# Twenty-four weight pairs spaced evenly over six token tiles, their casts cut in two, and query normalisers moved among the value groups

## What was changed

The pairs' places go from a table for each tile to one evenly spaced list. Numbered through tiles 2 to 7 (12 places each in tiles 2 to 4, then 8 each), the pairs stood at 1, 4, 7, 10, 13, 15, ... 54, 56 and now stand at 1, 3, 5, 8, 10, 12, ... 52, 55. By tile this is 5, 5, 5, 4, 3, 2 pairs in place of 4, 5, 5, 3, 4, 3. Each pair's quarters are cast in two groups: the two that are operands in the scratch `w_tmp` at its place, the two that go into the output buffer one place later, and only those wait for the store that empties the buffer. DVE's differences come two places behind the pair's place where it was one, POOL's sums one place behind where it was none. The normalisers of tokens 256 and up move between tiles (2, 2, 2, 1 in tiles 4 to 7; it was 2, 1, 2, 2), and in tile 4 they stand among the V groups where they stood behind the last Q group; their query loads are issued at the start of tile 4.

```diff
-PAIR_AFTER = {2: (1, 4, 7, 10), 3: (1, 3, 6, 8, 10), 4: (1, 3, 6, 8, 10),
-              5: (1, 3, 6), 6: (0, 2, 4, 6), 7: (0, 2, 4)}
+PAIR_AT = tuple(1 + (47 * k) // 20 for k in range(24))
-NORM_IN = {4: (0, 1), 5: (2,), 6: (3, 4), 7: (5, 6)}
+NORM_IN = {4: (0, 1), 5: (2, 3), 6: (4, 5), 7: (6,)}
-def pair_at(t, n):
-    if n not in PAIR_AFTER.get(t, ()):
-        return None
-    return sum(len(PAIR_AFTER[u]) for u in range(2, t)) + PAIR_AFTER[t].index(n)
+def pair_at(t, n, lag=0):
+    at = 12 * (min(t, TPS + 1) - 2) + 8 * max(t - TPS - 1, 0) + n - lag
+    return PAIR_AT.index(at) if at in PAIR_AT else None
 # SP
-                for g in {5: (0, 1), 6: (2,), 7: (3,)}.get(t, ()):
+                if t == TPS:
+                    for g in range(CPT):
+                        load_q(g)
+                for g in {5: (0, 1), 6: (2, 3)}.get(t, ()):
                     transpose_q(g)
                     load_q(g + CPT)
-                for n in range(12):
-                    k = pair_at(t, n)
-                    if k is not None:
-                        if k + 2 < NBLK:
-                            load_pair(k + 2)
-                        store_pair(k)
+                for n in range(12 if t <= TPS else 8):
+                    k = pair_at(t, n, 1)
+                    if k is not None and k + 2 < NBLK:
+                        load_pair(k + 2)
+                    if pair_at(t, n, 3) is not None:
+                        store_pair(pair_at(t, n, 3))
-                    if t == TPS and n == 6:
-                        for g in range(CPT):
-                            load_q(g)
 # DVE, tiles 2 to 7
-                    if pair_at(t, c - 1) is not None:
-                        pair_sums(pair_at(t, c - 1))
+                    pair_sums(pair_at(t, c, 2))
...
+                for c in range(CPT):
+                    for g, step in norms[2 * c:2 * c + 2]:
+                        normalise(g, step)
+                    pair_sums(pair_at(t, CPT + c, 2))
+                if t <= TPS:
                     for c in range(CPT):
                         q_fin(t, c)
...
+                        pair_sums(pair_at(t, 2 * CPT + c, 2))
                     cast_xt(t + 3, 0)
                     cast_xt(t + 3, 1)
-                    for g, step in norms:
-                        normalise(g, step)
 # ACT
+            def pair_casts(t, n):
+                k = pair_at(t, n, 1)
+                if k is not None:
+                    a11, a22, a12, a21 = w_quarters(k)
+                    if k >= 2:
+                        e.wait_ge(d_wbf[k % 2], 16 * (k // 2))
+                    elif k == 0:
+                        e.wait_ge(*w_cast(22))
+                    e.activation(a11, quarter(k, 0, 0), AF.Copy)
+                    e.activation(a22, quarter(k, 1, 1), AF.Copy).then_inc(act_pair, 1)
+                k = pair_at(t, n)
+                if k is not None:
+                    a11, a22, a12, a21 = w_quarters(k)
+                    e.wait_ge(*pair_there(k, 0))
+                    e.wait_ge(*pair_there(k, 1))
+                    if k >= 2:
+                        e.wait_ge(pool_pair, k - 1)
+                        e.wait_ge(dve_pair, k - 1)
+                    e.activation(a21, quarter(k, 1, 0), AF.Copy)
+                    e.activation(a12, quarter(k, 0, 1), AF.Copy)
 # POOL, tiles 2 to 7
-                    if pair_at(t, c) is not None:
-                        pair_sums(pair_at(t, c))
+                    pair_sums(pair_at(t, c, 1))
```

More of the change, by code:

```diff
@@ L963, in pair_sums @@
             def pair_sums(k):
+                if k is None:
+                    return
                 a11, a22, a12, a21 = w_quarters(k)
@@ L1181, in vector_program @@
                             kvt_fin(0)
-                        if pair_at(t, 2 * CPT + c - 1) is not None:
-                            pair_sums(pair_at(t, 2 * CPT + c - 1))
+                        pair_sums(pair_at(t, 2 * CPT + c, 2))
                     cast_xt(t + 3, 0)
                     cast_xt(t + 3, 1)
-                    for g, step in norms:
-                        normalise(g, step)
             out_sum(0, 0)
@@ L1394, in scalar_program @@
                         store_q(t - 1, 3)
-                    if pair_at(t, c) is not None:
-                        pair_casts(pair_at(t, c))
+                    pair_casts(t, c)
                 for c in range(CPT):
@@ L1400, in scalar_program @@
                         a_fin(0, CPT * (t - TPS) + c)
-                    if pair_at(t, CPT + c) is not None:
-                        pair_casts(pair_at(t, CPT + c))
+                    pair_casts(t, CPT + c)
                 if t <= TPS:
@@ L1407, in scalar_program @@
                             s_fin(0)
-                        if pair_at(t, 2 * CPT + c) is not None:
-                            pair_casts(pair_at(t, 2 * CPT + c))
+                        pair_casts(t, 2 * CPT + c)
             q_exp(5, 0)
@@ L1526, in gpsimd_program @@
                         ksum_fin(t // TPS)
-                    if pair_at(t, c) is not None:
-                        pair_sums(pair_at(t, c))
-                for n in range(CPT, 3 * CPT):
-                    if pair_at(t, n) is not None:
-                        pair_sums(pair_at(t, n))
+                    pair_sums(pair_at(t, c, 1))
+                for n in range(CPT, 3 * CPT if t <= TPS else 2 * CPT):
+                    pair_sums(pair_at(t, n, 1))
             for c in range(CPS):
```

## What the kernel has to compute

```python
q, k, v = x @ Wq.T, x @ Wk.T, x @ Wv.T            # 16 heads of 64
q, k = elu(q) + 1, elu(k) + 1
KV = einsum('bshd,bshe->bhde', k, v)
z  = einsum('bshd,bhd->bsh', q, k.sum(axis=1))    # the query normaliser
x  = layernorm(x + (q @ KV / (z + EPS)) @ Wo.T)
h  = silu(x @ (w_gate/127).T) * (x @ (w_up/127).T)  # int32 weights
x  = layernorm(x + h @ (w_down/127).T)
```

## Baseline

| | |
|---|---|
| time, median of 3 runs | 1432.34 us (1429.05 to 1540.79) |
| profiled execution | 1429.91 us |
| its span on the slowest core | 1428.4 us (the eight cores: 1420.2 to 1428.4) |
| PE busy | 1382.8 us (97%) |
| DVE busy | 1046.6 us (73%) |
| ACT, POOL busy | 477.8 us (33%), 567.6 us (40%) |
| HBM read, written | 195.04 MB, 57.67 MB |

### One profiled run, no edit

How to read it: one execution, slowest core, us unless ns; L and a number is a source line. 1 busy time by engine, 2 the same in 40 slices (tenths; PEclk the granted TensorE clock), 3 DMA queues, 4 the chain that set the end, 5 groups by cost and what they waited for, 6 DMA issues and landing times.

```text
span 1428.4 us, 21302 instructions; the slowest of 8 cores (1420.2 to 1428.4 us)
## 1 busy us (share of the span) xinstructions
PE 1382.8 (97%) x6434; PEld 629.3 (44%) x6564; DVE 1046.6 (73%) x1402; ACT 477.8 (33%) x725; POOL 567.6 (40%) x442
## 2 busy tenths in 40 slices
PE   6999989899999999999999999999999999999998
PEld 2444434344444444444444444444444444444443
DVE  2746755989778989766789886768988675777533
ACT  4424545453325554000454500035551002454200
POOL 2715644566017777100555520035553002444200
PEclk9999999999999999999999999999999999999999
DMA  9977798875996875683474447445453842444111
GB/s 288 316 246 237 223 288 248 267 259 169 227 299 198 288 241 185 219 211 105 162 243 153 140 163 182 153 141 170 174 169 130 192 133 101 175 153 155 47 68 67
DMA packets 133648, 270.89 MB, mean 190 GB/s; under 512 B 74912, under 2 KB 74912, under 8 KB 133408
## 3 DMA queue, kind: packets, MB, share of 16 engines
q1 hardware_dynamic: 128928, 261.13, 58.4%
q10 hardware_dynamic: 4608, 8.39, 1.8%
HBM read 195.04 MB, written 57.67 MB: 177 GB/s over the span
## 4 chain that ended last, share of the span: by engine, by line
PE 86%; DVE 5%; DMA 3%; issue 3%; POOL 1%; ACT 1%; SPq 0%; DVEq 0%; POOLq 0%; ACTq 0%
PE ps L703 39%; PE ps L737 22%; PE ps L628 14%; PE ps L694 7%; DMA w_stage<-wk 1%; DMA scr_gu<-wbf_a 1%; PE ps L757 1%; PE ps L791 1%; DVE texp L901 1%; PE ps L655 1%; PE ps L748 1%; DVE prod L942 1%; DVE z_f L949 0%; ACT texp L1269 0%; DMA ln1T<-ln_bf 0%
## 5 line engine op out<-in xcount | busy, mean ns | idle before, releaser
L703 PE MATMUL ps<-ln1T,ring_a 128*128 128x512 bf16 x992 | 239.0, 379 | 1.7
L1333 ACT ACTIVATE snap_g<-ps 128x512 f32<-128x512 f32 x144 | 85.8, 597 | 410.4 <-PE ps L703 410.4
L1505 POOL TENSOR_TENSOR stats<-stats,consts 128x1 f32<-128x1 f32 x64 | 35.4, 553 | 439.0 <-DVE stats L977 429.9
L703 PE MATMUL ps<-ln_sum,ring_a 128*128 128x512 bf16 x762 | 186.3, 379 | 4.1 <-DVE ln1T L1023 1.9
L737 PE MATMUL ps<-wd_sb,h_a 128*128 128x512 bf16 x731 | 164.8, 379 | 0.7
L737 PE MATMUL ps<-wd_sb,h_b 128*128 128x512 bf16 x727 | 164.6, 379 | 0.9
L703 PEld LDWEIGHTS ps<-ln1T,ring_a 128*128 128x128 bf16 x1024 | 99.9, 98 | 121.3 <-issue 1.4
L703 PE MATMUL ps<-ln1T,ring_b 128*128 128x512 bf16 x512 | 121.0, 379 | 0.0
L703 PEld LDWEIGHTS ps<-ln_sum,ring_a 128*128 128x128 bf16 x768 | 73.6, 97 | 98.6 <-issue 13.7
L1496 POOL TENSOR_TENSOR snap_g<-snap_g 128x512 f32<-128x512 f32 x48 | 60.8, 1267 | 140.2 <-ACT snap_g L1333 140.2
L1333 ACT ACTIVATE snap_u<-ps 128x512 f32<-128x512 f32 x144 | 83.7, 597 | 96.5 <-PE ps L703 51.2
(11 more groups left out here) (113 smaller groups left out, 2126.1 us busy)
## 6 DMA issues: line engine op xcount, KB each, us to landing
ring_a<-scr_gu SPq DMA_DIRECT2D x64, 896.0 KB, 5.5
ring_b<-scr_gu SPq DMA_DIRECT2D x32, 896.0 KB, 5.3
x_f<-x SPq DMA_DIRECT2D x32, 512.0 KB, 4.9
out<-outb SPq DMA_DIRECT2D x31, 512.0 KB, 2.9
wst<-wgi SPq DMA_DIRECT2D x24, 512.0 KB, 7.1
wst_w<-wdi SPq DMA_DIRECT2D x24, 512.0 KB, 6.3
scr_gu<-wbf_a SPq DMA_DIRECT2D x12, 896.0 KB, 5.5
scr_gu<-wbf_b SPq DMA_DIRECT2D x12, 896.0 KB, 6.6
```

Source lines behind the costliest of these rows:

```text
L703: mm = e.matmul(out, ring(n)[:, W_PART[i], j * 128:(j + 1) * 128], ln_operand(i, j), start=(j == 0 and not add), stop=(j == 3), skip_group ...
L1333: e.activation(snaps(b)[:, i, :], bank, AF.Copy).then_inc(act_snap, 1)
L1505: e.tensor_tensor(st[:, 15:16], st[:, 14:15], consts[:, 1:2], ALU.pow).then_inc(pool_rstd, 1)
```

## Expected

PE, 97% busy, was taken to bound the kernel, so only its stalls and lost clock could be won back. The terms 8 + 4 + 1 - 2 gave about 11 us of 1432, so 1421 us, likely range 1411 to 1431 us.

## Measured

Change in run time: +0.87%.

The changed kernel takes 1443.29 us (median of 4 runs, 1439.78 to 1445.21); the kernel before, beside it, 1431.09 us (4 runs). The ratio is 1.0087 (95% interval 1.0069 to 1.0105): about 12 us slower, where 11 us faster was forecast. (Ratios leave out executions in which one die ran at a lower clock; medians do not.)

The account below looks back on a forecast made before the run.

Parts of the forecast that it names:

- 8 us for the normalisers: At 250 to 261 us, DVE runs tile 4's two normalisers ahead of tile 5's first K results; hole and clock, about 8 us, should go.
- 4 us for the casts: At 177 us, ACT waits for a pair store's buffer; of about 11 us in all, under half, 4 us, is won.
- 1 us late in the stage: Tile 7 has a pair and a normaliser less on DVE, which may save 1 of 4.7 us of PE's later waits.
- 2 us for fuller tiles: Tile 5 gets a pair and a normaliser more; 2 us taken off for a new wait there.
- The step that failed: Pair buffer: as many places as before from DVE's sums to its rewriting; only the first two casts escape the wait; 4 us gain.
- The 13 us of free DVE time: Among tile 4's V groups, where the normalisers move, DVE was said to have 13 us of 25 free.
- The late waits: PE's later waits, 4.7 us, of which less DVE work in tile 7 may save 1 us.
- The strongest way to end slower: Fuller tiles 4 and 5 make DVE late for K results; several 2 to 4 us waits with low clock; about 1440 us.
- 19 us of holes and low clock: Between 175 and 275 us, PE's idle holes and lowered clock in three of four windows; some 19 us at most to win.

## Looking back

### Why the prediction was wrong

The prediction was 1421 us (1411 to 1431), from 8 us for the normalisers, 4 us for the casts, 1 us late in the stage, less 2 us for fuller tiles. Measured were 1443.29 us, 0.87% (0.69 to 1.05%) above the kernel before: one term of the sum was a loss of about 12 us, and the gains did not come.

**The main cause is the order in which SP issues transfers.** In the changed kernel the store of a finished weight pair stands behind a load that waits for the next pair's casts, wherever two pairs are two groups apart. With the two swapped, and everything else of the change kept, the ratio to the kernel before is 1.0002 (0.9985 to 1.0020); with that order alone put into the kernel before, it is 1.028 (1.026 to 1.030). In the trace a store whose sums were done at 247.6 us was issued at 254.96 us, and ACT waited 70.8 us in 16 waits for emptied buffers, where it had waited 13.4 us in 5. The exponentials and V results stand behind those waits in ACT's order, and PE behind them.

**The step that failed** was the claim that the buffer has as many places as before from DVE's sums to its rewriting, with a gain of 4 us on top. It counted places in the programs of DVE and ACT, and those counts were right: differences one place later than before, rewriting one place later too. It did not count the program of SP, which issues the store between the two, though the diff shows the load and the store with different lags in one loop. The term was a loss of about 12 us (0.85% of 1430 us, the difference of the two ratios 1.0087 and 1.0002), not a gain of 4. Even with the store moved ahead of the load the 4 us do not show: ACT then waits 18 to 30 us for the stores on the eight cores, against 11 to 20 us before.

**The normalisers: hole found, price wrong.** The prediction gave 8 us for taking two normalisers from in front of tile 5's first K results, and took off 2 us for a new wait in tile 5. That part of the change alone measured 0.9999 (0.9985 to 1.0012). The 6 us wait did go, but other waits came: 3.6 to 4.0 us on every core for tile 5's last K result, behind two differences of a pair (2.5 us) and a minimum of 2.34 us on DVE, and 0.7 to 5.3 us for a V result in tile 6, longest on the cores that end last. So the term for new waits was too small. The mean core gained 2.0 us, the slowest, which sets the time, nothing. The 13 us of free DVE time were also read from the wrong window: in the kernel before (core 2), the values of tile 4 run from 209.6 to 229.4 us, where DVE was free for 8.4 of 19.8 us.

**The late waits: right in direction.** PE's three listed waits between 320 and 425 us, 4.7 us, became two of 3.0 us together. Of those the prediction had counted on 1 us. The even list alone and the normalisers alone each show the shorter of the two, 1.1 to 1.2 us on every core, where it was 1.8 us on seven of eight.

**The strongest way to end slower: right side, wrong mechanism.** It feared DVE in the fuller tiles 4 and 5, at about 1440 us; that the measured time came near this was luck. With fuller tiles, spread normalisers and late sums all in place, and only the store moved ahead of the load, there was no slowdown (1.0002). The even list alone measured 1.0009 (0.9996 to 1.0022).

**The bound was not put to the test.** The prediction read 19 us of holes and low clock as the most that could be won, and no kernel here was faster than the one before beyond its interval. The time is within 2% as forecast, but that bound speaks of gains alone: it does not say that a ring can be made longer, as here, where PE reached the second stage 10.7 us later.

### What to carry to other kernels

When transfers of several streams share one issuing engine, read its program as a queue: every wait in it holds all that stands behind, whether or not that is ready (here one store for 7.4 us). Put a transfer that others wait for ahead of a prefetch with slack, and when lags are changed, walk the ring once through every engine, the issuing one too. A hole in front of a busy engine is worth less than its length where other waits stand close behind it: here 6.0 us went and 3.6 to 4.0 us came back.

### What the runs showed of the hardware

The same DVE minimum (128x1024, bf16) took 0.42 us with POOL idle and 2.34 us beside a sum on POOL. In the kernel before, while POOL stood idle for the 12.9 us up to 260.97 us:

```profile
259.02 0.42 DVE L901 TENSOR_SCALAR texp<-texp 128x1024 bf16<-128x1024 bf16 x1
```

With the normalisers' part alone it took 2.34 us, at 254.59 us, next to a sum on POOL from 254.34 to 256.64 us, and ended 0.29 us after that sum. The Trainium skill, "SBUF — State Buffer", section "Who interferes with whom", says that VectorE has one pair of ports for itself and shares a second with GpSimd, and that an instruction of either that takes the shared pair holds it to its end while the other waits; the trace agrees, with 2.34 against 0.42 us. Not every DVE instruction waits: the last step of a K result (L903) took 1.22 us at 251.06 us, while POOL worked from 250.64 to 251.98 us, and 1.22 us at 257.03 us with POOL idle. So a price read for DVE in a stretch where POOL rests does not carry to a stretch where it works, and the DVE busy time of a window holds such waiting.
